# Fused attention and mixture-of-experts layer: the experts' second layer with tokens on partitions, and rows of maxima written by the matmul's own copy

**Trace summary.** How to read it: one execution, slowest core, us unless ns; L and a number is a source line. 1 busy time by engine, 2 the same in 40 slices (tenths; PEclk the granted TensorE clock), 3 DMA queues, 4 the chain that set the end, 5 groups by cost and what they waited for, 6 DMA issues and landing times.

```text
span 199.4 us, 4615 instructions; the slowest of 8 cores (195.7 to 199.4 us)
## 1 busy us (share of the span) xinstructions
PE 172.6 (87%) x1573; PEld 88.1 (44%) x1573; DVE 164.7 (83%) x451; ACT 135.7 (68%) x213; POOL 140.2 (70%) x148
## 2 busy tenths in 40 slices
PE   4479958974962999999999999999999999979992
PEld 4344743543430344454544545444444434424662
DVE  5697876875690589999999999999899999999913
ACT  5795543411110388888988889888899999999911
POOL 8902959043950969898998999989989889982000
PEclk9957996799996699999999999999999999999998
DMA  4996249599998015344162432505336320000001
GB/s 104 253 270 230 70 89 300 69 182 209 301 187 236 24 21 175 34 158 154 41 188 31 162 124 72 179 27 176 90 111 181 112 84 5 0 4 0 3 0 54
DMA packets 10493, 23.48 MB, mean 118 GB/s; under 512 B 1496, under 2 KB 5372, under 8 KB 10342
## 3 DMA queue, kind: packets, MB, share of 16 engines
q1 hardware_dynamic: 10470, 23.19, 43.0%
HBM read 21.26 MB, written 1.65 MB: 115 GB/s over the span
## 4 chain that ended last, share of the span: by engine, by line
PE 47%; DMA 14%; DVE 11%; POOL 4%; issue 3%; SPq 2%; ACT 2%; POOLq 0%; DVEq 0%; ACTq 0%
PE ps L890 12%; PE ps L875 12%; PE ps L853 8%; DVE biased_s L1000 7%; DMA qs<-mT 6%; DMA comb_all<-comb_rows 5%; PE ps L272 4%; POOL z L820 4%; DMA k_parts<-parts_k 3%; DVE z L1017 2%; PE ps L222 2%; PE ps L223 2%; PE ps L221 2%; PE ps L903 1%; PE ps L937 1%
## 5 line engine op out<-in xcount | busy, mean ns | idle before, releaser
L820 POOL TENSOR_TENSOR z<-st,bias 128x512 f32<-128x512 f32 x70 | 88.6, 1282 | 14.0 <-ACT st L1088 13.2
L1000 DVE CUSTOM_DVE_ANT_0 biased_s<-ps,bias 128x512 f32<-128x512 f32 x128 | 82.8, 685 | 17.7 <-PE ps L853 13.9
L1095 ACT ACTIVATE pT<-z 128x1024 f32<-128x1024 f32 x64 | 67.2, 1060 | 0.4 <-DVE z L1017 0.2
L1088 ACT COPY st<-ps 128x512 f32<-128x512 f32 x70 | 39.4, 584 | 21.1 <-PE ps L875 20.3
L853 PE MATMUL ps<-ks,qs 126*128 126x512 bf16 x128 | 42.7, 395 | 2.9 <-DVE negmax L1000 1.9
L875 PE MATMUL ps<-qs,ks 128*128 128x512 bf16 (+1 forms) x128 | 39.6, 391 | 6.2 <-DMA qs<-mT 5.5
L890 PE MATMUL ps<-pT,vu 128*32 128x128 f32 x1024 | 41.0, 278 | 0.0
L1017 DVE TENSOR_TENSOR z<-ps,bias 128x512 f32<-128x512 f32 x58 | 38.7, 686 | 1.0 <-PE ps L875 1.0
L890 PEld LDWEIGHTS ps<-pT,vu 128*32 128x32 f32 x1024 | 24.2, 109 | 16.5 <-issue 13.7
L264 POOL TENSOR_TENSOR y<-yu,comb_all 128x512 f32<-128x512 f32 x16 | 20.3, 1277 | 12.8 <-DMA comb_all<-comb_rows 12.8
L853 PEld LDWEIGHTS ps<-ks,qs 126*128 126x128 bf16 x128 | 11.4, 100 | 32.6 <-DVE negmax L1000 18.9
(11 more groups left out here) (121 smaller groups left out, 160.6 us busy)
## 6 DMA issues: line engine op xcount, KB each, us to landing
bias<-bias_rel SPq DMA_DIRECT2D x16, 704.0 KB, 5.8
ks<-k_parts SPq DMA_DIRECT2D x15, 144.0 KB
bias<-w1T SPq DMA_DIRECT2D x4, 512.0 KB, 8.5
comb_all<-comb_rows SPq DMA_DIRECT2D x8, 256.0 KB, 11.0
qs<-q_parts SPq DMA_DIRECT2D x15, 72.0 KB
w2s<-w2T SPq DMA_DIRECT2D x1, 1024.0 KB, 9.1
k_parts<-parts_k SPq DMA_DIRECT2D x1, 768.0 KB, 5.6
x_keys<-x_k SPq DMA_DIRECT2D x2, 256.0 KB, 5.8
```

Source lines behind the costliest of these rows:

```text
L820: nc.gpsimd.tensor_tensor(z[:, k % Z_BUF, n, :], st[:, at % ST_BUF, :], bias[:, (k // QT) % BIAS_BUF, off:off + Q], ALU.add).then_inc(s_ga, 1)
L1000: nc.vector.tensor_tensor_reduce(biased_s[:, n, :], ps[:, n, :], bias[:, h % BIAS_BUF, off:off + 512], -1.0, HIGHEST, ALU.add, ALU.min, ne ...
L1088: nc.scalar.copy(st[:, at % ST_BUF, :], ps[:, key_bank(i // 2) + i % 2, :]).then_inc(s_mvd, 1)
L1095: nc.scalar.activation(pT[:, k % PT_BUF, :, :], z[:, k % Z_BUF, :, :], ACT.Exp).then_inc(s_e, 1)
```

**Starting point.**

- time before, median of 3: 201.83 us
- the profiled execution's own time: 201.15 us
- its span, slowest core (core 7): 199.4 us
- spans of the 8 cores: 195.7 to 199.4 us
- busy: PE / VectorE (DVE) / GpSimd (POOL) / ScalarE (ACT): 87% / 83% / 70% / 68%
- step pipeline: starts near 29.5 us

**Task.**

```python
xn = _layernorm(x, axis=-1)                     # x: (4, 1024, 128)
x = x + _L0_attn_ref(xn, ...) + _L0_ffn_ref(xn, ...)

# attention: 16 heads of 8 columns
proj = x @ w_in
k, v, q = jnp.split(proj, 3, axis=-1)
scores = jnp.einsum('bhqd,bhkd->bhqk', q, k) * scale
scores = scores + _tisa_bias(amplitudes, sharpness, offsets, s)[None]
weights = jax.nn.softmax(scores, axis=-1)
attn = jnp.einsum('bhqk,bhkd->bhqd', weights, v)
gated = out @ w_gate + b_gate                   # out: attn with its heads joined
a, g = jnp.split(gated, 2, axis=-1)
return a * jax.nn.sigmoid(g)

# experts: 8, each 128 -> 2 * 256 -> 128
probs = jax.nn.softmax((x @ router_w.T).astype(jnp.float32), axis=-1)
topk_w, sel = jax.lax.top_k(probs, 2)
combine = (jax.nn.one_hot(sel, E, dtype=dtype) * topk_w[..., None]).sum(axis=1)
h = jnp.einsum('td,eid->tei', x, w1)
gate = jax.nn.silu(h[..., :INTER])
y = h[..., INTER:] * gate
out = jnp.einsum('tei,ehi,te->th', y, w2, combine)
```

**Patch.** The second layer swaps its operands: the hidden values `yu` are the stationary tile, `w2s` moves, and the result has tokens on partitions, so each expert takes eight matmuls of 128 columns in place of two of 512. VectorE multiplies this result by the routing weight of each token (`comb`, read in place), and GpSimd adds it to `x_own`, once for each expert. The routing weights are no longer transposed, stored and broadcast by DMA, GpSimd's multiplications by them are gone, and so are the copy, transposes and addition at the end. For the maxima, four matmuls of 128 columns put two rows of 512 at partitions 96 and 97 of a bank, and ScalarE copies them straight into `qs`; the DMA and the GpSimd step of the last head are gone. The rows of ones in `ks` are written by GpSimd at the start of the second block, no longer by DMA. The store of `k_parts` and one of `q_parts` move into the first block.

```diff
-        KM = P - MPART
-
-        LM = slice(3 * COL_TILE, 3 * COL_TILE + MPART * QT)
+        MR = slice(3 * COL_TILE, 3 * COL_TILE + MPART)
         PAD = P // 2
 
...
-
-        def load_comb(sp, e):
-            src = comb_dram[e * QT:(e + 1) * QT, :].rearrange("r p -> (r p)").partition_broadcast(P)
-            sp.dma_start(comb_all[:, e, :], src).then_inc(s_ca[e], 16)
...
             if u >= YU_BUF:
-                dve.wait_ge(s_wt, u - YU_BUF + 1)
+                dve.wait_ge(s_dn, 2 * ((u - YU_BUF) // 2 + 1))
             nc.vector.scalar_tensor_tensor(out=yu[:, u % YU_BUF, :], in0=gsig[:, :], scalar=0.5, in1=ps[:, B_UP, :],
                                            op0=ALU.mult, op1=ALU.mult).then_inc(s_y, 1)
 
-        def weight(pool, u):
-            pool.wait_ge(s_y, u + 1)
-            pool.wait_ge(s_ca[u // 2], 16)
-            if u >= 2:
-                pool.wait_ge(s_dn, u - 1)
-            nc.gpsimd.tensor_tensor(y[:, u % 2, :], yu[:, u % YU_BUF, :], comb_all[:, u // 2, :],
-                                    ALU.mult).then_inc(s_wt, 1)
-
-        def down(pe, u):
-            pe.wait_ge(s_wt, u + 1)
-            if u == 0:
-                pe.wait_ge(s_cc, 1)
-                pe.wait_ge(s_w2, 16)
-            nc.tensor.matmul(ps[:, B_FFN, :], w2s[:, u // 2, u % 2, :], y[:, u % 2, :],
-                             start=(u == 0), stop=(u == UNITS - 1)).then_inc(s_dn, 1)
+        def down(pe, e, half):
+            if half == 0:
+                pe.wait_ge(s_y, 2 * e + 2)
+                if e:
+                    pe.wait_ge(s_wd, e)
+                else:
+                    pe.wait_ge(s_w2, 16)
+            for t in (2 * half, 2 * half + 1):
+                for i in range(2):
+                    mm = nc.tensor.matmul(ps[:, B_FFN, t * P:(t + 1) * P], yu[:, (2 * e + i) % YU_BUF, t * P:(t + 1) * P],
+                                          w2s[:, e, i, :], start=(i == 0), stop=(i == 1))
+            mm.then_inc(s_dn, 1)
+
+        def weight(dve, e):
+            dve.wait_ge(s_dn, 2 * e + 2)
+            if e >= 2:
+                dve.wait_ge(s_acc, e - 1)
+            nc.vector.tensor_tensor(wtd[:, e % 2, :, :], ps[:, B_FFN, :].rearrange("p (t d) -> p t d", t=QT),
+                                    comb[:, e, :].unsqueeze(2).to_broadcast([P, QT, D]), ALU.mult).then_inc(s_wd, 1)
+
+        def sum_expert(pool, e):
+            pool.wait_ge(s_wd, e + 1)
+            if e:
+                pool.wait_ge(s_acc, e)
+            nc.gpsimd.tensor_tensor(x_own[:, :, :], x_own[:, :, :], wtd[:, e % 2, :, :], ALU.add).then_inc(s_acc, 1)
...
-                sp.wait_ge(s_vz, 1)
+                sp.dma_start(w2s[:, :, :, :], w2T).then_inc(s_w2, 16)
+
+
                 sp.wait_ge(s_z, ROWS)
-                for i in range(ROWS):
-                    sp.dma_start(ks[KM:P, i, :], ones[:, :]).then_inc(s_one, 16)
-                sp.dma_start(w2s[:, :, :, :], w2T).then_inc(s_w2, 16)
-
-
                 sp.wait_ge(s_zq, 1)
                 sp.wait_ge(s_p1[0], 1)
                 load_first_q(0)
@@ -329,12 +320,14 @@
                 load_first_q(2)
                 sp.wait_ge(s_bc, 1)
                 sp.dma_start(bias_dram.rearrange("h (n c) -> n h c", c=512), bias_h[:, :]).then_inc(s_bst, 16)
+                store_q(2)
                 sp.wait_ge(s_p3, G - 1)
                 for m in range(NPART):
+                    if m == 1:
+                        sp.wait_ge(s_bst, 16)
+                        load_bias(sp, 0)
                     sp.dma_start(ks[m * RPART:(m + 1) * RPART, 0, :], parts_k[0:HD, :, :]).then_inc(s_rl[0], 16)
-                sp.wait_ge(s_bst, 16)
-                load_bias(sp, 0)
...
-                sp.wait_ge(s_one, 16 * ROWS)
+                sp.dma_start(k_parts.rearrange("h d n t -> (h d) n t"), parts_k[:, :, :]).then_inc(s_pst, 16)
 
             @block.gpsimd
             def _(pool):
...
-                pool.wait_ge(s_z, ROWS)
                 pool.wait_ge(s_wl, 2)
-                nc.gpsimd.memset(ks[LM, (H - 1) % ROWS, :], 1.0).then_inc(s_lone, 1)
-                pool.wait_ge(s_lone, 1)
-                tiles = [ident_b[LM, LM.start + n * QT:LM.start + (n + 1) * QT].unsqueeze(2).to_broadcast(
-                    [MPART * QT, QT, P]) for n in range(MPART)]
-                nc.gpsimd.tensor_tensor(own[LM, :, :], tiles[0], tiles[1], ALU.add).then_inc(s_sel, 1)
-                pool.wait_ge(s_sel, 1)
 
             @block.vector
...
-        FIRST = [(-1, 0, 0, 0, 0, 1, 3)] + [(k, 0, 0, 0, 0, 1, 3) for k in FILL]
-        LATER = [(T_LAG + 2 + QT * i, 1, 1, 1, 2, 3, 6) for i in range(UNITS - len(FIRST))]
-        GATE_AT, UP_AT, TANH_AT, SILU_AT, TIMES_AT, WEIGHT_AT, DOWN_AT = zip(
+        FIRST = [(-1, 0, 0, 0, 0)] + [(k, 0, 0, 0, 0) for k in FILL]
+        LATER = [(T_LAG + 2 + QT * i, 1, 1, 1, 2) for i in range(UNITS - len(FIRST))]
+        GATE_AT, UP_AT, TANH_AT, SILU_AT, TIMES_AT = zip(
             *((k, *(k + lag for lag in lags)) for k, *lags in FIRST + LATER))
+        DOWN_AT = [(TIMES_AT[2 * e + 1] + 1, TIMES_AT[2 * e + 1] + (2 if 2 * e >= len(FIRST) else 1)) for e in range(E)]
+        WEIGHT_AT = [b + 1 for _, b in DOWN_AT]
+        SUM_AT = [b + 1 for _, b in DOWN_AT]
         SPLIT_AT = [None, None, 0, 0, 0, 0, 4, 5]
         DRAIN_AT = STEPS
         LATE_MAX = 1
         WEIGH_SOONER = STEPS + 5
...
-        TURN_AT = [max(DOWN_AT[-1] + 1 + h, h * QT + OUT_AT + 2) for h in range(H)]
+        TURN_AT = [max(WEIGHT_AT[-1] + 1 + h, h * QT + OUT_AT + 2) for h in range(H)]
...
-                def load_max(h):
-                    sp.wait_ge(s_mc, h + 1)
-                    if h >= ROWS:
-                        sp.wait_ge(s_t, 2 * QT * (h - ROWS + 1))
-                    sp.dma_start(qs[KM:P, h % ROWS, :].rearrange("n (t q) -> n t q", q=P),
-                                 mT[:, h % 2, :]).then_inc(s_mr[h % ROWS], 16)
-
                 def load_first_bias(h):
                     sp.wait_ge(s_wl, min(E, (h - 1) * BW // (2 * I) + 1))
                     load_bias(sp, h)
                     if h + 1 < ROWS:
                         load_rows(sp, h + 1)
-                    load_comb(sp, h + 1)
-
-
-                sp.wait_ge(s_cc, 1)
-                sp.dma_start(comb_dram, comb_rows[:, :]).then_inc(s_cst, 16)
-                sp.dma_start(q_parts.rearrange("h n d t -> n h d t")[2], part(0, 2)).then_inc(s_pst, 16)
-                sp.dma_start(k_parts.rearrange("h d n t -> (h d) n t"), parts_k[:, :, :]).then_inc(s_pst, 16)
-                sp.wait_ge(s_cst, 16)
-                load_comb(sp, 0)
+
+
                 sp.wait_ge(s_pst, 16 * (NPART + 1))
                 load_rows(sp, 1)
                 load_bias(sp, 1)
-                load_comb(sp, 1)
                 load_rows(sp, 2)
-                load_comb(sp, 2)
                 for h in range(2, BIAS_BUF - 1):
                     load_first_bias(h)
                 for k in range(LAST):
                     if (h := head_at(k, MAX_AT)) is not None:
-                        if h < H - 1:
-                            load_max(h)
                         if h == 0:
+                            sp.wait_ge(s_mc, 1)
                             load_first_bias(BIAS_BUF - 1)
-                            for e in range(BIAS_BUF + 1, E):
-                                load_comb(sp, e)
                             sp.dma_start(wg[:, :], w_gate).then_inc(s_late, 16)
...
+                for i in range(ROWS):
+                    nc.gpsimd.memset(ks[MR, i, :], 1.0).then_inc(s_one, 1)
+                pool.wait_ge(s_one, ROWS)
...
-                def spread_last_max():
-
-                    pool.wait_ge(s_mc, H)
-                    pool.wait_ge(s_sel, 1)
-                    pool.wait_ge(s_mp, SPLIT * H)
-                    nc.gpsimd.tensor_tensor(qs[LM, (H - 1) % ROWS, :].rearrange("n (t q) -> n t q", q=P),
-                                            last_mT[LM, :].unsqueeze(1).to_broadcast([MPART * QT, QT, P]),
-                                            own[LM, :, :], ALU.mult).then_inc(s_lm, 1)
-
                 for k in range(LAST):
                     if (h := head_at(k, QT)) is not None:
                         split_max(h)
-                    if k == (H - 1) * QT + MAX_AT:
-                        spread_last_max()
                     for i in tiles_of(k - T_LAG, G_):
                         add(i)
                     for e in (e for e in range(E) if SPLIT_AT[e] == k):
                         w1_rest(pool, e)
-                    for u in units(WEIGHT_AT, k):
-                        weight(pool, u)
+                    for e in (e for e in range(E) if SUM_AT[e] == k):
+                        sum_expert(pool, e)
...
-                        nc.tensor.matmul(ps[:, n, :], qs[0:KM, h % ROWS, t * P:(t + 1) * P],
-                                         ks[0:KM, h % ROWS, n * 512:(n + 1) * 512],
+                        nc.tensor.matmul(ps[:, n, :], qs[0:KC, h % ROWS, t * P:(t + 1) * P],
```

(103 more changed lines are left out.)

10 lines of the change are left out of this document (removed).

**Effect.** The edit cost 4.3% of the run time.

| | before | changed |
|---|---|---|
| median | 201.68 us (4 runs) | 210.69 us (4 runs) |
| ratio | | 1.0432, 95% interval 1.0361 to 1.0504 |
| spans of the 8 cores, profiled run | 195.7 to 199.4 us | 203.4 to 209.3 us |

The kernel became slower by 4.3%, where 196.5 us had been forecast. First the core summary, then two stretches by window, and waits of several engines. They answer to the earlier trace rows.

A forecast was written before the change was run, and what follows sets the result against it. From about 70 us TensorE was taken to bound the step pipeline, VectorE close behind; before that, DMA waits. Gains of 9.6 us against 4.1 given back made -5.5 us: 196.5 us, range 193 to 200.5.

The forecast's parts named there:

- the first waits go (9 us gained): Before about 70 us, TensorE's waits for the first head's maxima DMA and for GpSimd's products both go: 9 us gained.
- 5.5 + 3.5 - 1 + 1.5: TensorE's waits 5.5 + 3.5 us, less 1 for VectorE's new products in the same steps, and 1.5 of slow clock.
- the second layer is even on TensorE: In the second layer TensorE streams as many columns as before, so its matmuls were taken as even.
- the rival forecast: Small f32 matmuls' weight loads don't hide, 0.1 us each of 64, products exposed in full: 206.7 us; slower given 0.09.
- VectorE's products cost 1.5 us because it has 1 us free in 20: Eight VectorE products near 0.69 us, four in the steady stage with 1 us free in 20: 1.5 us charged.
- the maxima cost 2.6 us over all heads, 0.16 a head: Three more 128-column matmuls for each head's maxima, near 0.16 us, all on the path: 2.6 us over 16 heads.
- the tail loses 0.6 us: At the end of the kernel four transposes go, near 0.6 us gained.
- the strongest way to the other side: Weight loads not hiding, VectorE's products in full and maxima: 6.4 + 5.5 + 2.6 = 14.5 us against 9.6; slower given 0.09.

**Why the prediction was wrong.**

The forecast was 196.5 us (193 to 200.5) against 210.7 measured, and on the wrong side. The step that failed is the charge for the new second layer: nothing for its matmuls on TensorE, and 1.5 us for VectorE's products. From head 4 to head 15 alone the two cost 6.2 us.

**The main cause is where the second layer and its product stand, not how much work they are.** The pipeline has four steps for each head. In every second of the six steady heads (4 to 9) the changed kernel puts half of an expert's second layer (0.89 us of TensorE) into the step with the next unit's gate, and VectorE's product (0.68 us) into the step of the sigmoid's product, steps in which that engine already had much to do. Scores have only two banks and wait for VectorE's maxima, so neither engine can run far ahead, and a step lasts about as long as the fuller of the two. Steps of 2.01 and 2.49 us became 3.14 and 3.09, and two heads take 19.00 us in place of 16.98. Three changes of place or size showed it. The old second layer moved into the gate step of the old kernel, with no new work, took each of six heads from 8.49 to 8.98 us, 2.9 us of the 3.9 by which the whole grew (201.3 to 205.2). The new second layer spread over the free steps of two heads, with all of its work, brought two heads from 19.00 back to 17.45 us on cores at full clock. VectorE's product and GpSimd's sum cut to 4 columns, in place, brought them to 18.11 and left the gate step at 3.13. So of the 2.02 us in two heads, 0.33 are the maxima, 0.14 the new work as such, and 1.55 its place. From head 4 to head 15, on cores at full clock, the kernel before takes 88.5 us, with the new maxima alone 91.0, with the second layer spread 91.9, and the changed kernel 97.2: 2.5 us are the maxima, 0.9 the new work, nearly all of it for the last expert, and 5.3 its place. The whole is 9.0 us slower. Of that, cores at full clock lose 6 (3.1 ahead at head 4, 8.7 behind from there, 0.4 at the end); on the core that sets the time in the profiled run a low clock adds some 4, in head 11 and at the end.

**That the first waits go (9 us gained): right in kind and near in size, and more than half of it lost at the start.** The terms given for it (5.5 + 3.5 - 1 + 1.5) add up to 9.5, not 9; with 9.5 the forecast would be 196 us. Replacing the old way of the maxima alone, in the kernel before, brought head 4 forward by 6.9 us, though the routing broadcasts stayed, and the whole to 199.6 us. In the changed kernel the steps from 2 to 16 take 35.3 us where they took 43.2: 7.9 gained. But 4.7 us were lost before step 2, for which the forecast had no term, and head 4 is only 3.1 us early. The first maxima start 2.7 us later, as TensorE waits 5.3 to 7.2 us for the first head's key rows, two of whose three loads now stand behind the bias load, and the first two steps take 2.0 us more; behind that wait the granted clock was 0.55 to 0.60 (core 0, 32 to 40 us) and an f32 matmul instruction took 0.63 us in place of 0.39. With the key rows loaded first the pipeline started 1.2 us earlier, and VectorE then waited 2.8 to 3.7 us for the bias, so the rest is not the order of these two alone and stays open. Four of the steps from 2 to 6 take 3.15 to 3.3 us; VectorE's products and GpSimd's sums together cost 1.45 us in the first heads, where 1 us was charged.

**That the second layer is even on TensorE: right as work, and the failing step as a cost.** Four matmuls of 128 columns (eight instructions) take 0.89 us for half an expert, 1.78 for all, against 1.72 for the two of 512 columns before (0.86 each). The weight loads hide; the rival forecast feared that they would not. The Trainium skill, "TensorE: Matmul & The Clock Gate", section "Back-to-back issue gap", says that the spacing of small matmuls is set by the weight load and the matmul together; the trace shows hardly any of the weight load's part here: the 8 instructions follow each other every 0.111 us, and a quarter of an instruction on 512 columns (0.43 us) is 0.107. What the sum left out is that the same work costs by its place: the old 0.86 us, moved by two steps, cost another 0.49 a head.

**That VectorE's products cost 1.5 us because it has 1 us free in 20: wrong.** The free time was read from a mean over 20 us, and lay in other steps than the sigmoid's, where VectorE already had 2.5 us. Cutting product and GpSimd's sum to 4 columns gave back 0.89 us in two heads and 3.7 from head 4 to head 15. Only 0.52 of the 0.89 is the sigmoid step. The sum, charged at nothing, also stood ahead of GpSimd's splitting of the next head's maxima, and TensorE waited 0.3 us for that in each steady head behind an expert's; what VectorE and GpSimd each cost was not separated. Moved into a step that has only maxima and one addition, the product cost no more than 0.2 us in its head.

**That the maxima cost 2.6 us over all heads, 0.16 a head: right in the steady heads, too little beyond.** With them alone a steady head took 0.165 us more, each of the five heads behind them 0.29, and the stretch from head 15 to the end 30.4 us in place of 29.0: 3.9 us from head 4 on. The total is near 2.6 only if one stops at head 15 (2.5 us). ScalarE's copy grew from 0.27 to 0.58 us and was charged at nothing; whether it has a part in this was not tried.

**That the tail loses 0.6 us: not seen.** From head 15 to the end the cores at full clock take 29.4 us against 29.0. As the new maxima alone take 30.4, the rest of the change gives back 1.0 us of their 1.4; whether the four transposes are in it was not tried. Three of the eight showed a granted clock of 0.67 to 0.83 in one or two 10 us windows of their last 30 us; on these the tail took 32 to 34 us, and one of them sets the time. From 180 to 190 us TensorE was busy for 8.31 us on core 3, with a clock of 0.71, and for 8.32 us on core 0, with 1.00. Why only these three fell to a lower clock stays open.

What the prediction had named as the strongest way to the other side (weight loads that don't hide, products exposed in full at 5.5 us, 206.7 us) was half right. The products, with GpSimd's sums, did cost 5.2 us (1.45 in the first heads, 3.7 from head 4 on). The weight loads did hide, and the matmuls cost by their place instead.

**What to carry to other kernels.**

In a software pipeline with one buffer pair between two engines, cost a piece of work by the step it is put in: write down each engine's work for every step of the period, and sum the larger of the two. Then look at what a third engine does next: a sum on GpSimd that is on no one's way holds up whatever stands behind it in GpSimd's order. A mean over many steps, even one that says 20.00 of 20, gives no price for added work. When a trace after a change shows every engine less busy and a chain that hops between them, look for alternating step lengths before looking for slower instructions, and first try moving the work by a step or two.

**What the runs showed of the hardware.**

Two kernels, the one with the second layer spread and the one with the product cut, had cores with a granted clock near 0.82 in all 16 runs, on two chips, while the kernel before showed it in 2 of 14 runs beside them, the one with the maxima alone in none of 4, the changed kernel in none of 4, and that with its key rows loaded first in 1 of 4. The mean hides that it is constant; core 0 of the repeated run of the spread kernel:

```profile
88.00:122.00 34.00, 34.00 (x340) 18.49 (x339) 28.17 (x73) 26.07 (x40) 23.92 (x25) 0.81 0.33 108
```

TensorE is full in this window as it is on a core at 1.00, and the core takes 211 us in place of 198. The level stands between 1.2 and 2.4 GHz. The Trainium skill, "TensorE: Matmul & The Clock Gate", section "Seeing it yourself", tells of a peak-current limiter that takes a whole die to 13/16 of the clock when three of its cores run dense matmuls. The 0.81 agrees. The whole die does not: in the repeated runs cores 0 and 1 alone had it in one, and cores 2 and 3 alone in another, always in pairs. Why the spread kernel meets it in every run and the kernel before, with TensorE as full, seldom does, was not tried and stays open; it means that the 5.3 us of placement are shown by the heads of cores at full clock and not by a faster device time.
